# Routed experts in blocks of 128 slots, with two scatter-add targets, conditional weight loads and a plain fp32 down product

## The diff under test

Blocks have 128 slots, and 127 of them are run. The token buffers G and result buffers Yb become four each. A gather reads only rows of real tokens (indices out of bounds are skipped; G is zeroed once), and runs two blocks ahead. Scatter-adds go to `out` in even blocks and to a second tensor `out2` in odd ones; each waits for the last one to the same tensor. `out2` is filled with zeros before, and at the end one DMA adds it onto `out`. A block's weights are loaded only where its expert differs from that of the block two before it (the same buffer). The down product is two plain fp32 matmuls from the loaded weights, so that the splits of wdn and of the transposed activations, and the third rounding step on VectorE, fall away; ScalarE alone copies activations and scales results. The gate/up product is still split, in every block.

```diff
-BLK = 256
-NBLK = 79
+BLK = 128
+NBLK = 127
...
-    G = carve(5120, 2, 2, DM)
-    Yb = carve(9216, 2, 2, DM)
+    G = carve(5120, 4, DM)
+    Yb = carve(7168, 4, DM)
...
+            sp.dma_start(out2.rearrange("(t p) d -> p t d", p=P), zero_rows.unsqueeze(1).to_broadcast([P, NT + 1, DM]))\
+                .then_inc(zeros_stored, 16)
...
                 e = sp.value_load(expert_i[0:1, ds1(s)], min_val=0, max_val=NE - 1)
+                fresh = sp.value_load(fresh_i[0:1, ds1(s)], min_val=0, max_val=1)
                 ge(sp, wgu_lo, s - 1)
-                sp.dma_start(wgu[:, u], w_gu[e]).then_inc(wgu_loaded[u], 16)
-                ge(sp, wdn_lo, s - 1)
-                sp.dma_start(wdn[0:FH, u], w_dn[e]).then_inc(wdn_loaded[u], 16)
...
+                sp.dma_start(wgu[:, u % 2], w_gu[e], cond=fresh).then_inc(wgu_loaded[u % 2], 16)
+                ge(sp, y_ready, s - 1)
+                sp.dma_start(wdn[0:FH, u % 2], w_dn[e], cond=fresh).then_inc(wdn_loaded[u % 2], 16)
...
+                ge(pool, gathered[u], 16 * r)
+                pool.tensor_copy(gidx[:, u:u + 1], meta[:, ds1(s), 0]).then_inc(gidx_ready, 1)
+                ge(pool, gt_ready, s - 3)
                 pool.wait_ge(gidx_ready, s + 1)
                 settle()
-                for q in range(2):
-                    pool.indirect_dma_start(G[:, u, q], None, Hd, bass.IndirectOffsetOnAxis(gidx[:, u, q, 0:1].bitcast(U32), 0))\
-                        .then_inc(gathered[u], 16)
+                pool.indirect_dma_start(G[:, u], None, Hd[0:NT * P, :],
+                                        bass.IndirectOffsetOnAxis(gidx[:, u:u + 1].bitcast(U32), 0),
+                                        bounds_check=NT * P - 1, oob_is_err=False).then_inc(gathered[u], 16)
+
+            def add(s, r, u):
...
+                ge(pool, added[u % 2], 16 * half(r, u))
+                pool.tensor_copy(aidx[:, u:u + 1], meta[:, ds1(s), 0]).then_inc(aidx_ready, 1)
+                pool.wait_ge(aidx_ready, s + 1)
+                pool.wait_ge(y_done, s + 1)
+                settle()
+                pool.indirect_dma_start((out, out2)[u % 2], bass.IndirectOffsetOnAxis(aidx[:, u:u + 1].bitcast(U32), 0), Yb[:, u], None,
+                                        compute_op=ALU.add).then_inc(added[u % 2], 16)
...
-                if not isinstance(s, int) or 1 < s + 1 < NBLK:
-                    gather(s + 1, 1 - u, r if u == 0 else r + 1)
-                if not isinstance(s, int) or s >= 2:
-                    add(s - 2, u)
...
+                gather(s + 2, r + (u + 2) // 4, (u + 2) % 4)
+                add(s - 2, r if u >= 2 else r - 1, (u + 2) % 4)
...
+            pool.dma_start(out[0:NT * P, :], out2[0:NT * P, :], accum_op=ALU.add, max_dma_last_dim=8192).then_inc(merged, 16)
...
+            def block_act(s, r, u):
+                before = (r if u else r - 1, (u - 1) % 4)
+                turned_act(s - 1, u - 1)
+                split_up(s + 1, r + (u + 1) // 4, (u + 1) % 4)
+                act.wait_ge(gu_ready, s + 1)
+                ge(act, act_done, s - 1)
+                act.activation(act_s[:, u % 2, :], ps[:, 2 + u % 2, 0:FE], ACT.Silu).then_inc(silu_done, 1)
+                turned(s + 1, u + 1)
+                scaled(s - 1, *before)
...
-                for q in range(2):
-                    for f in range(2):
-                        i = product(ps[:, 5 + q, :], lambda h: aTp[:, 0, h, f, q * P:(q + 1) * P],
-                                    lambda h: wdnp[:, u, h, f], f == 0, f == 1)
-                    i.then_inc(y_ready, 1)
+                pe.wait_ge(at_sb, s + 1)
+                pe.wait_ge(wdn_loaded[u % 2], 16 * (half(r, u) + 1))
+                ge(pe, y_done, s - 1)
+                for f in range(2):
+                    i = pe.matmul(ps[:, 5 + u % 2, :], aT[:, u % 2, f], wdn[0:FH, u % 2, f], start=(f == 0), stop=(f == 1))
+                i.then_inc(y_ready, 1)
...
+            dve.memset(G[:, :, :], 0.0).then_inc(g_zeroed, 1)
...
+            dve.memset(fresh_i[:, 0:2], 1)
+            dve.tensor_tensor(fresh_i[:, 2:NBLK], expert_f[:, 2:NBLK], expert_f[:, 0:NBLK - 2], ALU.not_equal).then_inc(expert_ready, 1)
...
             def block_dve(s, r, u):
...
+                split_up(s + 1, u + 1)
+                dve.wait_ge(silu_done, s + 1)
+                ge(dve, at_ready, s - 1)
+                dve.tensor_tensor(act_m[:, u % 2, :], act_s[:, u % 2, :], ps[:, 2 + u % 2, FE:2 * FE], ALU.mult).then_inc(act_done, 1)
+                turned(s + 1, u + 1)
```

More of the change, by code:

```diff
@@ L227, in program @@
     iota_f = sb("iota_f", [P, NE])
-    blk_i = sb("blk_i", [1, NBLK], I32)
+    blk_i = arena[0:1, 10, 3, 0:NBLK].bitcast(I32)
     blk_f = sb("blk_f", [1, NBLK])
@@ L239, in program @@
     le = region[0:1, 0:NBLK * NE].rearrange("p (n e) -> p n e", e=NE)
-    expert_f = sb("expert_f", [1, NBLK])
+    expert_f = region[0:1, NBLK * NE:NBLK * NE + NBLK]
     expert_i = sb("expert_i", [1, NBLK], I32)
+    fresh_i = sb("fresh_i", [1, NBLK], I32)
     meta = sb("meta", [P, NSLOT // P, 2], I32)
-    gidx = sb("gidx", [P, 2, 2, 2], I32)
-    aidx = sb("aidx", [P, 2, 2], I32)
+    gidx = sb("gidx", [P, 4], I32)
+    aidx = sb("aidx", [P, 4], I32)
     arena_flat = arena[:, :, :, :].rearrange("p s t l -> p (s t l)")
@@ L257, in two_parts @@
         return t
-    GTp = two_parts("GTp", P, 1, KT, BLK)
+    AT_BANK = (4, 7)
+    GTp = two_parts("GTp", P, 2, KT, BLK)
     wgup = two_parts("wgup", P, 2, KT, 2 * FE)
-    wdnp = two_parts("wdnp", FH, 2, 2, DM)
-    aTp = two_parts("aTp", FH, 1, 2, BLK)
+    aT = arena_flat[0:FH, 20480:20480 + 4 * BLK].rearrange("p (q f l) -> p q f l", q=2, f=2)
+    assert parts_at <= arena_offset + 4 * 20480
     Hd = nc.dram_tensor("Hd", [NT * P + BLK, DM], F32, kind="Internal").ap()
+    out2 = nc.dram_tensor("out2", [NT * P + BLK, DM], F32, kind="Internal").ap()
     listd = nc.dram_tensor("listd", [NSLOT, 2], I32, kind="Internal").ap()
@@ L283, in program @@
     wdn_loaded = [sem(f"wdn_loaded{u}") for u in range(2)]
[L284 to L289, removed]
+    gathered = [sem(f"gathered{u}") for u in range(4)]
+    gt_ready, gt_hi, gt_lo, gu_ready, silu_done, act_done, at_ready, at_sb, y_ready, y_done, gidx_ready = (
+        sem(n) for n in ("gt_ready", "gt_hi", "gt_lo", "gu_ready", "silu_done", "act_done", "at_ready", "at_sb", "y_ready",
+                         "y_done", "gidx_ready"))
+    wgu_hi, wgu_lo = (sem(n) for n in ("wgu_hi", "wgu_lo"))
+    added = [sem(f"added{c}") for c in range(2)]
+    merged, g_zeroed = sem("merged"), sem("g_zeroed")
     prep_order = sem("prep_order")
@@ L292, in program @@
     zero_rows = Yb[:, 1]
-    def ds2(s):
-        return bass.ds(2 * s, 2)
     def ds1(s):
@@ L303, in ge, with steps, no_block, half @@
             eng.wait_ge(s, value)
[L305 to L316, removed]
+    def steps(eng, step):
+        last = (NBLK - 4) // 4
+        for s in range(8):
+            step(s, s // 4, s % 4)
+        with eng.Fori(2, last) as r:
+            for u in range(4):
+                step(4 * r + u, r, u)
+        for s in range(4 * last, NBLK):
+            step(s, s // 4, s % 4)
+    def no_block(s):
+        return isinstance(s, int) and not 0 <= s < NBLK
+    def half(r, u):
+        return 2 * r + u // 2
     setup_pool = sem("setup_pool")
@@ L386, in _ @@
             sp.wait_ge(zero_ready, 1)
-            sp.dma_start(Hd[NT * P:NT * P + BLK, :].rearrange("(a p) d -> p a d", p=P), zero_rows).then_inc(zeros_stored, 16)
-            sp.dma_start(out[NT * P:NT * P + BLK, :].rearrange("(a p) d -> p a d", p=P), zero_rows).then_inc(zeros_stored, 16)
+            sp.dma_start(Hd[NT * P:NT * P + BLK, :], zero_rows).then_inc(zeros_stored, 16)
+            sp.dma_start(out[NT * P:NT * P + BLK, :], zero_rows).then_inc(zeros_stored, 16)
+            sp.dma_start(out2.rearrange("(t p) d -> p t d", p=P), zero_rows.unsqueeze(1).to_broadcast([P, NT + 1, DM]))\
+                .then_inc(zeros_stored, 16)
             with sp.Fori(0, B // 2) as r:
@@ L405, in load_weights @@
                 e = sp.value_load(expert_i[0:1, ds1(s)], min_val=0, max_val=NE - 1)
+                fresh = sp.value_load(fresh_i[0:1, ds1(s)], min_val=0, max_val=1)
                 ge(sp, wgu_lo, s - 1)
-                sp.dma_start(wgu[:, u], w_gu[e]).then_inc(wgu_loaded[u], 16)
-                ge(sp, wdn_lo, s - 1)
-                sp.dma_start(wdn[0:FH, u], w_dn[e]).then_inc(wdn_loaded[u], 16)
-            for s in range(2):
-                load_weights(s, 0, s)
+                sp.dma_start(wgu[:, u % 2], w_gu[e], cond=fresh).then_inc(wgu_loaded[u % 2], 16)
+                ge(sp, y_ready, s - 1)
+                sp.dma_start(wdn[0:FH, u % 2], w_dn[e], cond=fresh).then_inc(wdn_loaded[u % 2], 16)
             sp.wait_ge(scattered, 16 * NT * TOPK)
             sp.dma_start(meta[:, :, :], listd.rearrange("(p n) c -> p n c", p=P)).then_inc(meta_loaded, 16)
-            steps(sp, load_weights, 2, NBLK - 1)
```

(197 more changed lines are left out.)

## What the kernel has to compute

```python
scores = jax.nn.sigmoid(x @ gate_w)                    # x: 2048 tokens x 512, 32 experts
topk_w, topk_i = jax.lax.top_k(scores, 6)
topk_w = topk_w / (jnp.sum(topk_w, -1, keepdims=True) + 1e-20)
combine = jnp.sum(jax.nn.one_hot(topk_i, 32) * topk_w[..., None], axis=1)
g = jnp.einsum('td,edf->tef', x, wg)                   # wg, wu: 32 x 512 x 192
u = jnp.einsum('td,edf->tef', x, wu)
routed = jnp.einsum('tef,efd,te->td', jax.nn.silu(g) * u, wd, combine)   # wd: 32 x 192 x 512
shared = jax.nn.silu(x @ sg) * (x @ su) @ sd
```

## The kernel as it stood

| | before |
|---|---|
| measured, median of 3 | 2853.95 us |
| profiled execution, span | 2874.6 us |
| TensorE busy, whole span | 2335.7 us (81%) |
| VectorE / ScalarE / GpSimd busy | 62% / 39% / 35% |
| chain that ended last: DMA out<-region,aidx | 12% |
| chain that ended last: DMA region<-Hd,gidx | 3% |
| DMA in all | 202.94 MB |
| w_gu loads | 79 of 768 KB, 6.1 us from issue to landing |
| gathers / scatter-adds | 158 each, 5.2 / 6.1 us to landing |

### Its profile

How to read it: one execution, slowest core, us unless ns; L and a number is a source line. 1 busy time by engine, 2 the same in 40 slices (tenths; PEclk the granted TensorE clock), 3 DMA queues, 4 the chain that set the end, 5 groups by cost and what they waited for, 6 DMA issues and landing times.

```text
span 2874.6 us, 30068 instructions
## 1 busy us (share of the span) xinstructions
PE 2335.7 (81%) x8735; PEld 1380.7 (48%) x8740; DVE 1790.1 (62%) x2159; ACT 1118.5 (39%) x2355; POOL 1005.1 (35%) x790
## 2 busy tenths in 40 slices
PE   3668998567999576999665999897688889888886
PEld 1223443223444233444222444643587778787775
DVE  7994564995464897465699456351465556565553
ACT  3332552432453432454332345200354445454443
POOL 1440120350121252021053022047566556655554
PEclk7788898688899677899688899899799999999998
DMA  4000000000000000000000000202588789887876
GB/s 164 0 0 0 8 1 1 0 0 1 8 1 2 0 0 1 10 1 1 1 0 0 0 1 1 106 30 63 148 238 206 204 217 241 210 212 206 209 199 130
DMA packets 68942, 202.94 MB, mean 71 GB/s; under 512 B 11697, under 2 KB 12209, under 8 KB 68194
## 3 DMA queue, kind: packets, MB, share of 16 engines
q0 software_dynamic: 38464, 82.96, 14.3%
q1 hardware_dynamic: 30370, 118.69, 12.0%
HBM read 150.50 MB, written 51.12 MB: 70 GB/s over the span
## 4 chain that ended last, share of the span: by engine, by line
PE 39%; DVE 20%; issue 16%; DMA 15%; POOL 7%; ACT 2%; POOLq 1%; DVEq 0%; ACTq 0%; SPq 0%
DVE arena L1162 14%; DMA out<-region,aidx 12%; PE ps L857 9%; PE ps L880 8%; PE ps L869 5%; POOL listd L476 3%; POOL out L512 3%; DMA region<-Hd,gidx 3%; PE ps L897 2%; PE ps L822 2%; PE ps L800 2%; PE ps L977 1%; PE ps L834 1%; PE ps L828 1%; PE ps L808 1%
## 5 line engine op out<-in xcount | busy, mean ns | idle before, releaser
L782 PE MATMUL ps<-arena,ident 128*128 128x512 f32 x512 | 330.0, 803 | 174.6 <-POOL arena L463 141.9
L463 POOL TENSOR_TENSOR arena<-arena,Cr 128x2048 f32<-128x2048 f32 (+1 forms) x64 | 276.8, 4325 | 527.2 <-DVE arena L1162 527.2
L469 POOL TENSOR_TENSOR arena<-arena,prob_scale 128x496 f32<-128x496 f32 x128 | 129.6, 1012 | 834.5 <-DVE prob_scale L1262 834.5
L1162 DVE TENSOR_TENSOR_SCAN arena<-arena 128x2048 f32<-128x2048 f32 x64 | 407.8, 6372 | 0.0
L977 PE MATMUL ps<-wgup,GTp 128*128 128x384 f32 x1896 | 353.8, 341 | 4.2 <-DVE GTp L1420 4.2
L977 PEld LDWEIGHTS ps<-wgup,GTp 128*128 128x128 f32 x1896 | 330.5, 190 | 4.8 <-DVE GTp L1420 4.8
L512 POOL DMA_INDIRECT out<-region,aidx x158 | 284.1, 1798 | 112.7 <-POOL aidx L506 58.2
L1256 DVE TENSOR_REDUCE nm<-ps 128x2 f32<-128x992 f32 x128 | 152.5, 1191 | 250.4 <-PE ps L857 250.4
L782 PEld LDWEIGHTS ps<-arena,ident 128*128 128x128 f32 x512 | 124.8, 257 | 354.7 <-POOL arena L463 173.0
L857 PE MATMUL ps<-arena 32*128 32x512 f32 x512 | 267.2, 673 | 12.7 <-ACT arena L637 12.7
L977 PE MATMUL ps<-wdnp,aTp 96*128 96x512 f32 x948 | 266.3, 435 | 1.6 <-DVE aTp L1433 1.6
(11 more groups left out here) (234 smaller groups left out, 3653.2 us busy)
## 6 DMA issues: line engine op xcount, KB each, us to landing
region<-in_w_gu SPq DMA_DIRECT2D x79, 768.0 KB, 6.1
region<-in_w_dn SPq DMA_DIRECT2D x79, 384.0 KB, 4.3
Hd<-arena SPq DMA_DIRECT2D x16, 256.0 KB, 5.9
out<-X SPq DMA_DIRECT2D x16, 256.0 KB, 2.0
X<-in_x SPq DMA_DIRECT2D x1, 3072.0 KB
region<-Hd,gidx POOLq DMA_INDIRECT x158, 5.2
out<-region,aidx POOLq DMA_INDIRECT x158, 6.1
ctx<-in_ctxT SPq DMA_DIRECT2D x4, 512.0 KB, 3.5
```

The costliest lines, as they stand in the source:

```text
L463: pool.tensor_tensor(hs[n % 3][:, e:], hs[n % 3][:, e:], Cr[:, n % 2, :].unsqueeze(1).to_broadcast([P, KT - e, L]), ALU.mult).then_inc(hc_ ...
L782: i = pe.matmul(ps[:, e, :], ident[:, :], hs[n % 3][:, e], start=(n == 0), stop=(n == DS - 1))
L1162: dve.tensor_tensor_scan(flat(hs[n % 3]), flat(dA[n % 2]), flat(dBu[n % 2]), 0.0, ALU.mult, ALU.add).then_inc(scan_done.sem, 1)
```

## Measured

New time over old: 1.0516, so slower.

The changed kernel takes 3003.14 us (median of four, 2995.59 to 3004.69) against 2853.51 us for the kernel before: a ratio of 1.0516, 95% interval 1.0458 to 1.0575. It is slower by about 150 us, where 63 us less were forecast. Every ratio here compares fast runs alone, with runs of the kernel before taken beside it (medians of 2840.86 us beside the first three experiments and 2861.77 us beside the last).

What follows compares the result with a forecast made beforehand. With the gather and scatter-add waits gone, GpSimd was to bound the routed experts at 5.6 us a block: 711 us for 127 against 814, 103 less. Merge (30 us) and zeroing (10) left net -63: 2790 us, range 2715 to 2870.

Steps and rivals of the forecast that it cites:

- 63 us less were forecast: Whole kernel: routed experts 103 us shorter, less merge 30 us and zeroing 10 us, net about -63 us.
- what remains is the engines' own work: Routed experts: with both waits removed, TensorE needs 4.9 us and GpSimd 5.5 us a block, 127 times; about 5.6 us set.
- The way named for a slower end: Gate/up split on ScalarE and VectorE, 127 times, makes 6.6 us a block: 2920 us; slower was given 0.15.
- Waits to go: Routed experts: GpSimd's 118.6 us for scatter-adds and TensorE's 144.6 us before token transposes, for gathers, are both removed.
- Engine prices: Work per block of 128 slots in the routed experts: TensorE 4.9 us, GpSimd 5.5 us.
- GpSimd as the next limit: Routed experts: GpSimd's index copies, issue, gather and scatter set about 5.6 us a block, 711 us for 127.
- the forecast of 2790 us: Whole kernel's expected time, range 2715 to 2870 us; faster by over 2% was given 0.5.
- The twelve up products: TensorE, each routed block: twelve up products at 0.187 us, 2.24 us.
- two plain fp32 down products: TensorE, each routed block: two at 0.87 us, 1.75 us, priced from the shared experts' fp32 products.
- Terms at both ends: Costs added outside the routed blocks: zeroing out2, 10 us on the path, and the final merge, 30 us.
- The merge: Very end: 4 MB of out2 added onto out in DRAM with nothing beside it, estimated at 30 us.
- Zeroing out2: Ahead of the token stores on the same queue: 4.4 MB, some 20 us of transfer, 10 counted on the path.

Runs made afterwards that it cites:

- the first three experiments: Changed kernel with, separately: down loads reordered behind gate/up loads, 2809.82 us; weights loaded for every block, 3195.85 us; down product's split put back, 2894.32 us.
- beside the last: Kernel before, blocks of 256 kept, with only SyncE's down load made to wait for the down product of block s-2: 2992.1 us, ratio 1.0469.

## Looking back

### Why the prediction was wrong

**The main cause: one wait in SyncE's queue.** With the down product taken from raw weights, the down weights' buffer is free only when the down product two blocks back has ended, and no longer when its split has. SyncE issues its loads in order, so the next gate/up load, whose own buffer is free, stands behind that wait. Near 2400 us it was issued 4.4 us before its split began, and ScalarE stood idle for the last 3.3 of them; in the kernel before it was issued 11.6 us ahead and was there in time. In all ScalarE waits 314.6 us for these loads (18.4 us before). With only the order of the loads moved, so that the down load of two blocks earlier follows each gate/up load, the wait fell to 48.7 us and the time from 3003.14 to 2809.82 us, 0.9924 of the kernel before (interval 0.9884 to 0.9963). The other way round, the late wait alone, put into the old kernel with blocks of 256, cost 4.7% (1.0469, interval 1.0402 to 1.0536). The wait therefore explains the whole slowdown, with blocks of either size.

**Where the prediction failed.** It said that the change removes both waits, GpSimd's for scatter-adds and TensorE's for gathers, and that "what remains is the engines' own work", 5.6 us a block. Measured were 7.39 us. That step priced what each engine does, and it looked at the waits of GpSimd and TensorE, but never asked what SyncE's queue waits for after the change: it put ScalarE's wait for loads at nothing, and it was 314.6 us. The diff shows it in one line: SyncE's wait on `wdn_lo` (the down weights' split is done) became one on `y_ready` (the down product is done).

**The way named for a slower end was the wrong one.** It was that the gate/up weights' split on ScalarE and VectorE, now done 127 times, would make a block 6.6 us long. The block did become long, 7.39 us, but with the same 127 splits and the loads' order moved it takes 5.85 us. With the down product's two splits put back into every block of the changed kernel, and with them the earlier release of the down weights' buffer, the time was 1.0181 of the kernel before, not 1.0516: more splits, and less time.

**Waits to go: right for the scatter-adds, not for the gathers.** GpSimd's waiting for the previous scatter-add, 118.6 us, is 0.0 in the main group of its index copies, and is still 0.0 there with the loads reordered. TensorE's waiting for gathers fell from 144.4 to 37.9 us in the changed kernel, where it waited elsewhere; with the loads reordered it is 118.0 us. GpSimd then sets the pace, at 5.85 us a block, and TensorE waits for what GpSimd issues, even two blocks ahead.

**Engine prices: nearly right, seen once the wait was gone.** GpSimd as the next limit was right: 5.6 us a block were forecast, and 5.85 us measured with the loads reordered (about 5.7 in the middle of the stage). Over 127 blocks the difference is 32 us, and the forecast of 2790 us would have been 20 us low for that kernel. Against the kernel before, though, that kernel gains 0.8% (ratio 0.9924), some 20 us, where 63 us were forecast. GpSimd's longer block explains 32 us of what is missing; where the rest lies is not shown. The twelve up products at full clock take 2.35 us, forecast 2.24; two plain fp32 down products 1.88 us, forecast 1.75.

**Terms at both ends: right.** The merge took 24.8 us, forecast 30. Zeroing out2 was forecast at 10 us on the path, and the stretch that holds it became 9.9 us longer: from the shared weights' load to the first list scatter are 1899.36 - 1830.58 = 68.8 us before and 1901.30 - 1822.65 = 78.7 us after.

**The wait also cost TensorE part of its clock.** Three windows of the changed kernel, granted clock in the third column from the end, and the twelve up products of the first one:

```profile
2403.60:2408.20 4.60, 4.59 (x14) 4.15 (x15) 0.55 (x1) 0.58 (x2) 3.06 (x4) 0.50 0.88 240
2408.20:2411.60 3.40, 3.18 (x10) 1.58 (x8) 2.08 (x3) 1.99 (x3) 0.00 (x0) 0.75 0.36 101
2411.60:2416.70 5.10, 4.93 (x22) 3.34 (x22) 2.08 (x2) 3.15 (x5) 2.61 (x3) 1.00 0.55 104
```

```profile
2404.21 4.21 PE L982 MATMUL ps<-wgup,GTp 128*128 128x384 f32 x12
```

After idle times of 1.91 and 2.25 us, in two blocks running, the clock is 0.50, 1.2 of 2.4 GHz, and twelve up products take 4.21 us; one block on, at 1.00, the same twelve take 2.36. The Trainium skill (TensorE: Matmul & The Clock Gate, Part 1: The HAM clock gate) says that the slow clock is the default and that activity releases it; these rows agree. Over the stage the granted clock is 0.87, and 0.95 in the kernel with the loads reordered; the up products keep TensorE busy 367.0 and 304.2 us, 63 us apart. How much of these 63 us the kernel's time paid is not shown, as TensorE is not always what the chain waits for.

### What to carry to other kernels

When a product reads loaded weights directly instead of a converted copy, look up what now frees the buffer and which block's step that is, then read the loading engine's queue from top to bottom: a load with a late wait delays every load behind it. The queue's total of waiting does not show this (587.4 us before, 536.8 after, over 800 us). Order loads in one queue by when their buffers come free, not by the block they belong to. A load's row is short whatever it costs (0.34 us here, with 4.41 us in flight): compare the time of its issue with the time its reader is ready, before and after a change. The Trainium skill says the same of the profile (Perfetto Trace Analysis, Per-instruction lifecycle): of a DMA the whole movement of data lies outside the window shown for the instruction.

### What the runs showed of the hardware

- **The same load took longer where more loads were issued.** In the chain the gate/up load of 768 KB took 4.41 and 5.09 us in the changed kernel, where half of the blocks skip theirs, and 6.2 to 6.7 us with a load for every block. Which other transfers slow it was not taken apart.
- **GpSimd pays 0.85 to 0.89 us between an index copy and the indirect DMA that reads it.** In the kernel with the loads reordered two such gaps, about 1.75 us of 5.85 us a block, are the largest piece of that engine's cycle that moves no data. A block of 128 slots pays both, as one of 256 did (0.86 and 0.88 us).
- **Adding 4 MB in DRAM onto 4 MB took 22.9 us to land**, as one DMA with nothing beside it.
